# One layer of a selective-scan block with a box-window layer, on eight cores: VectorE's order in a slot, the masked decays on GpSimd, and the statistics' last steps moved to GpSimd

## The chip, the cores and the metric

The kernel runs on all 8 cores of one Trainium2 chip. Each core takes one image of the batch of eight, and no core waits for another. The metric is the time of the slowest core in microseconds, as a median over runs.

## The reference

Input: x of shape (8, 64, 64, 384), float32. Two layers, each with a group norm (32 groups) ahead and a residual add behind it. Cut to what matters:

```python
# layer 0, on gn(x), L = 4096 tokens per image, 12 heads of 64, state 16, chunks of 64
zxbcdt = xf @ W_in                                  # z | x,B,C | dt
dt  = softplus(dt_raw + dt_bias);  A = -exp(A_log)
xBC = silu(depthwise_conv3x3(xBC) + b_conv)         # 9 taps
y   = within-chunk term  (C B^T * decay matrix) (x dt)
    + state term         C * exp(cumsum) * state    # the state is carried from chunk to chunk
    + D * x
y   = layernorm(y) * gamma + beta
y   = (y * silu(z)) @ W_out;   x = x + y
# layer 1, on gn(x): box sums of 5 along the width and 20 along the channels
x = x + num / denum
```

## The kernel before

The image is taken as 8 tiles of 512 tokens (`TILES`), each tile as 4 slots of 128 tokens (`SUBS`), so that `walk_scan` calls `slot(t, u, i)` 32 times; s = 4t + i is the running number. Each engine has its own program, written out by hand in the order in which it issues, with semaphores between the engines; there is no planner. So an engine's order around the change is just the order of the lines in its `slot`, and a wait holds up all that stands behind it on that engine. While tile t is scanned, the projections, the convolution and the SiLU of tile t + 1 are made in between (`left` counts the tiles that remain, and this work is missing in the last tile; the x of tile t + 2 is projected in slot 3).

VectorE in one slot: statistics of y of the slot before (bn_stats on `y_sums`, L1392, and the aggregate, L1395, stand at the end of the slot's code), then added rows of the output (`add_half(1)`, which calls `add_out`, L1228 and L1233, in slots 0 and 2), masked B C products `bc_m`, `bc_scaled` and `x_dt` (L1347 to L1351), the mask product `mix` (L1360), `add_half(0)` in slots 1 and 3, the gain out of `ring` (L1363), the state step in two halves (L1368, L1382), the gate product (L1196), and between them the convolution's taps. The taps (L1173, 48 for three pairs of channel chunks in a tile, the first tap of each being ScalarE's) are dealt out to a slot's four places 0 to 3 by the table `CONV_PARTS[i][n]`, with entries (pair, from, to); `BCP` is the small convolution of B and C (L1216, L1219). `conv_part(3)` stands ahead of the second half of the state step, in slot 2 behind the gate product.

GpSimd in one slot: `ln_root` (the root of the variance, L427, and minus mean times root, L429), whose operands VectorE lays into `ln_vm` (L1399 the mean's sign, L1400 the variance plus epsilon, the guard), and then `mask_decays` of the next slot, two products of 128x768 (`a_hi`, `a_lo`, L440), from which TensorE makes the decay sums (`sum_decays_of`, L726). These sums are made in odd slots only: those of the slot itself and those of the next one.

ScalarE in one slot: exponents of the decay sums into `mix` (odd slots), normalised y (`y_norm`), the store of a projected chunk (`store_xbc`), `x_d`, the store of the C rows (`store_cs`), SiLU of z into `gate`, `y_scale` (`y_affine`), in slot 2 `x_high`, the spread of the state into `state_diag` (`spread_state`), and the SiLUs of finished channels. Nearly all of it is recorded at one line, L863, so one goes by the tiles' names.

TensorE in one slot: transposes (L707 to L713), in odd slots the last third of z (`z_proj(.., 2)`, L559), then decay sums, one chunk of the input projection (L522), `middle()` (z's first third or the first output projection, L570), transposed C rows (L757), `state_products` (L739), `y_transpose` (L578), a second chunk, D times x (L672), `late()` (z's second third or the second output projection), `mixed` (L689) and `of_state` (L679), with which `y_sums` is complete. `of_state` waits for `state_spread`, `mixed` for `mix_ready`; an output projection waits for the SiLU of z (`z_stored`) and for rows added before (`out_added`), since all share the bank `proj[1]`.

## Time and profile before

| | |
|---|---|
| median of 2 runs | 849.31 us (849.09 to 849.54) |
| the profiled execution | 850.28 us, span of its slowest core 848.5 us |
| spans of the eight cores | 844.0, 846.3, 844.7, 846.1, 842.8, 848.5, 847.8, 844.8 us |
| mean granted TensorE clock of the cores | 0.970 to 0.977 |
| busy: TensorE, VectorE, ScalarE, GpSimd | 748.3, 729.0, 562.1, 216.0 us |

The profile is that of the slowest core. The scan's 32 slots lie between some 105 and 705 us of the span, the second layer behind them. A busy share is an average over stages with different limits: it doesn't say what ends a slot. The granted clock is a share of full speed; it has two levels, 1.2 and 2.4 GHz.

### The profile page before, as it was taken

Reading aid. Unit: us, or ns where it says so; the run is one execution under the profiler, and the core shown is the slowest. Engines: PE = TensorE matmul, PEld = TensorE weight load, DVE = VectorE, ACT = ScalarE, POOL = GpSimd, SP = SyncE. Lnnn points to the kernel's source line nnn. Section 1 sums busy time; section 2 is a strip of 40 time slices with the busy share of each in tenths; the row PEclk is TensorE's granted clock in tenths of the full one; section 3 lists DMA queues with packets and bytes.
Section 4 is the critical chain, followed back from the end, with each engine's and each line's share of the span. In section 5 each row is a group of like instructions: output and inputs, shape, how many; then the busy total and the mean of one; then the engine's idle time right before and its main releaser. Section 6 shows DMA issues by size and latency. Waiting matters only on the chain. (4 is left out here: it accounts for less than half of the span.)

```text
span 848.5 us, 17181 instructions; the slowest of 8 cores (842.8 to 848.5 us)
## 1 busy us (share of the span) xinstructions
PE 748.3 (88%) x6768; PEld 619.5 (73%) x6768; DVE 729.0 (86%) x1167; ACT 562.1 (66%) x1155; POOL 216.0 (25%) x213
## 2 busy tenths in 40 slices
PE   0399598999999999999999999999989996799995
PEld 0254486778778777877787887778777775799995
DVE  4689499999999999999999899999995643389996
ACT  0264568786776777687775777786775761588884
POOL 2004632111112221111111132111113100155655
PEclk9999799999999999999998999999999998799998
DMA  8800000000000000000000000000000001011111
GB/s 248 267 1 1 0 1 2 2 20 2 20 2 20 15 5 20 1 21 1 20 1 20 1 20 20 1 20 2 19 2 20 21 2 41 10 56 51 63 58 65
DMA packets 17775, 24.66 MB, mean 29 GB/s; under 512 B 2816, under 2 KB 14240, under 8 KB 17312
## 3 DMA queue, kind: packets, MB, share of 16 engines
q1 hardware_dynamic: 17696, 23.57, 8.8%
q8 instruction: 54, 0.88, 0.4%
q14 instruction: 25, 0.20, 0.1%
HBM read 17.28 MB, written 6.29 MB: 28 GB/s over the span
## 5 line engine op out<-in xcount | busy, mean ns | idle before, releaser
L1173 DVE SCALAR_TENSOR_TENSOR conv_out<-conv_in,w_conv,conv_out 128x512 f32<-128x512 f32 x336 | 261.5, 842 | 2.2 <-ACT conv_out L863 2.2
L427 POOL TENSOR_TENSOR ln_rs<-ln_vm,minus_half 128x1 f32<-128x1 f32 x32 | 17.6, 549 | 468.3 <-DVE ln_vm L1400 468.3
L570 PE MATMUL proj<-gate,w_out 128*128 128x256 f32 x540 | 123.5, 383 | 2.1 <-DVE xb L1228 1.8
L570 PEld LDWEIGHTS proj<-gate,w_out 128*128 128x128 f32 x540 | 102.4, 192 | 17.1 <-issue 3.1
L863 ACT ACTIVATE gate<-proj 128x512 f32<-128x512 f32 x48 | 28.3, 590 | 72.9 <-PE proj L559 72.7
L863 ACT ACTIVATE y_affine<-turned,chan 128x128 f32<-128x128 f32 x192 | 70.0, 458 | 5.8 <-PE turned L578 5.8
L863 ACT ACTIVATE state_diag<-state 32x512 f32<-32x512 f32 x96 | 60.0, 625 | 11.2 <-DVE state L1368 10.5
L679 PE MATMUL y_sums<-state_diag,cs 96*64 96x384 f32 x256 | 48.4, 499 | 12.4 <-ACT state_diag L863 12.4
L863 ACT ACTIVATE x_d<-conv_out,d_chan 128x128 f32<-128x128 f32 x192 | 59.3, 391 | 0.0
L863 ACT ACTIVATE y<-y_sums,ln_rs 128x768 f32<-128x768 f32 x32 | 31.6, 989 | 38.4 <-issue 22.1
L559 PE MATMUL proj<-xz_hi,w_z_hi 128*128 128x256 f32 x288 | 54.4, 298 | 1.4 <-DVE xb L1228 1.4
L689 PEld LDWEIGHTS y_sums<-x_dt,mix 64*64 64x64 f32 x1536 | 47.3, 135 | 10.1 <-issue 5.1
L440 POOL TENSOR_TENSOR a_tri<-a_lo,upto_rel 128x768 fp32r<-128x768 f32 x32 | 54.1, 1689 | 0.0
L689 PE MATMUL y_sums<-x_dt,mix 64*64 64x64 f32 x1536 | 51.7, 220 | 2.5 <-DVE mix L1360 2.5
L440 POOL TENSOR_TENSOR a_tri<-a_hi,upto_rel 128x768 fp32r<-128x768 f32 x32 | 48.1, 1502 | 12.8 <-PE ring L726 12.7
L559 PE MATMUL proj<-xz_lo,w_z_hi 128*128 128x256 f32 x288 | 50.3, 284 | 0.0
L559 PE MATMUL proj<-xz_hi,w_z_lo 128*128 128x256 f32 x288 | 50.0, 282 | 0.0
L823 PE MATMUL turned<-xres,conv_out 128*128 128x128 f32 x384 | 49.3, 279 | 0.7 <-ACT conv_out L863 0.7
L863 ACT ACTIVATE conv_out<-proj 128x384 f32<-128x384 f32 x86 | 36.3, 493 | 19.8 <-PE proj L814 19.8
L863 ACT ACT_TABLE_LOAD x36 | 46.2, 1283 | 1.9 <-PEq L1508 1.3
L823 PEld LDWEIGHTS turned<-xres,conv_out 128*128 128x128 f32 x384 | 46.6, 196 | 0.9 <-issue 0.9
L559 PEld LDWEIGHTS proj<-xz_hi,w_z_hi 128*128 128x128 f32 x288 | 41.7, 192 | 6.3 <-issue 4.5
(178 smaller groups left out, 1724.8 us busy)
## 6 DMA issues: line engine op xcount, KB each, us to landing
xb<-in_x SPq DMA_DIRECT2D x8, 768.0 KB, 14.5
xres<-in_x SPq DMA_DIRECT2D x16, 384.0 KB, 3.9
out<-gate SPq DMA_DIRECT2D x32, 192.0 KB, 1.9
gate<-in_w_xbc SPq DMA_DIRECT2D x1, 1152.0 KB, 9.2
conv_out<-in_w_z SPq DMA_DIRECT2D x1, 1152.0 KB, 9.1
w_out<-in_w_out SPq DMA_DIRECT2D x1, 1152.0 KB, 10.2
xres<-in_band_c SPq DMA_DIRECT2D x1, 220.5 KB, 2.7
mix<-in_to_group SPq DMA_DIRECT2D x2, 48.0 KB, 7.6
```

Of the source, the lines that this page charges most:

```text
L427: e.tensor_tensor(ln_rs[:, 0:1], ln_vm[:, 0:1], minus_half[:, 0:1], ALU.pow).then_inc(y_rstd, 1)
L440: e.tensor_tensor(a_tri[:, part].rearrange("p (h l) -> p h l", h=HEADS), a.unsqueeze(2).to_broadcast([P, HEADS, CK]), upto_rel[:].unsqueez ...
L559: mm = e.matmul(proj[1][:, c * HALF:(c + 1) * HALF], w[:, k, (2 * q + c) * P:(2 * q + c + 1) * P], x[:, k], start=(n == 0 and k == 0), sto ...
L570: mm = e.matmul(proj[1][:, n * HALF:(n + 1) * HALF], w_out[:, k, m * P:(m + 1) * P], gate[:, h, k], start=(k == 0), stop=(k == ZC - 1))
L679: mm = e.matmul(y_sums[own, j, 0:HB], cs[:, j, own], state_diag[:, c, j], start=False, stop=True, tile_position=(0, c * CK), skip_group_ch ...
L689: e.matmul(y_sums[own, k // (HEADS // 2), at:at + HD], mix[own, s % 2, k * CK:(k + 1) * CK], x_dt[own, i % 2, k * HD:(k + 1) * HD], start= ...
L823: mm = e.matmul(turned[:, n, k * P:(k + 1) * P], src[:, i % 2, k * P:(k + 1) * P], band, start=True, stop=True)
L863: return e.activation(out, in_, func, **kw)
L1173: e.scalar_tensor_tensor(out=acc, in0=conv_in[:, c, dy:ROWS + dy, dx:dx + W], scalar=w_conv[:, c, tap:tap + 1], in1=acc, op0=ALU.mult, op1 ...
```

## The change

It does five things. (1) `CONV_PARTS` deals the taps otherwise: in slot 1, 6, 4 and 4 at places 1 to 3 instead of 8, 4 and 2; in slot 2, 4, 7 and 3 instead of 6, 5 and 3; in slot 3, the B/C convolution alone at place 1, then 3 and 3. The number of each slot stays. (2) VectorE takes the mask product ahead of the taps of place 1 in even slots; in odd slots the taps of place 1 come first and `add_half(0)` now stands ahead of the mask product. (3) The guard and the mean's sign leave VectorE: GpSimd adds epsilon, and makes minus mean times root as one operation with two steps. (4) GpSimd makes the first of the two masked decays of an even slot ahead of `ln_root`, as soon as `y_sums` is complete, and the second behind it. (5) TensorE makes the last third of z behind the slot's decay sums.

```diff
@@ -72,9 +72,9 @@
 
 CONV_PARTS = [
     [[], [(0, 0, 4)], [(0, 4, 10)], [(0, 10, 14)]],
-    [[], [(0, 14, TPP), (1, 0, 6)], [(1, 6, 10)], [(1, 10, 12)]],
-    [[], [(1, 12, TPP), (2, 0, 2)], [(2, 2, 7)], [(2, 7, 10)]],
-    [[], [(BCP, 0, TAPS), (2, 10, 13)], [(2, 13, TPP)], []],
+    [[], [(0, 14, TPP), (1, 0, 4)], [(1, 4, 8)], [(1, 8, 12)]],
+    [[], [(1, 12, TPP)], [(2, 0, 7)], [(2, 7, 10)]],
+    [[], [(BCP, 0, TAPS)], [(2, 10, 13)], [(2, 13, TPP)]],
 ]
 SILUS = [(), (0, 1), (2, 3), (BC, 4, 5)]
 IN_PROJ = [(1, (2, 3)), (1, (4, 5)), (1, (BC,)), (2, (0, 1))]
@@ -224,7 +224,7 @@
 
         ln_st = sb("ln_st", P, 2, 6)
         ln_mv = sb("ln_mv", P, 2)
-        ln_vm = sb("ln_vm", P, 2)
+        ln_vm = sb("ln_vm", P, 1)
         ln_rs = sb("ln_rs", P, 2)
         y_affine = sb("y_affine", P, ZC, P)
         a_dt = y_affine[:].rearrange("p c n -> p (c n)")[:, 0:NSUB * HEADS]
@@ -422,21 +422,24 @@
 
             def ln_root(sp):
 
+                e.wait_ge(y_stats, sp * 3 + 3)
+                e.wait_ge(y_normed, START + sp)
+                e.tensor_scalar(ln_vm[:], ln_mv[:, 1:2], EPS, None, ALU.add).then_inc(y_var, 1)
                 e.wait_ge(y_var, sp + 1)
-                e.wait_ge(y_normed, START + sp)
-                e.tensor_tensor(ln_rs[:, 0:1], ln_vm[:, 0:1], minus_half[:, 0:1], ALU.pow).then_inc(y_rstd, 1)
+                e.tensor_tensor(ln_rs[:, 0:1], ln_vm[:], minus_half[:, 0:1], ALU.pow).then_inc(y_rstd, 1)
                 e.wait_ge(y_rstd, START + sp * 2 + 1)
-                e.tensor_tensor(ln_rs[:, 1:2], ln_vm[:, 1:2], ln_rs[:, 0:1], ALU.mult).then_inc(y_rstd, 1)
+                e.tensor_scalar(ln_rs[:, 1:2], ln_mv[:, 0:1], ln_rs[:, 0:1], -1.0, ALU.mult, ALU.mult).then_inc(y_rstd, 1)
 
             root(0)
             e.wait_ge(consts_loaded, 16 * len(CONSTS))
             e.wait_ge(late_consts_loaded, 16 * len(LATE_CONSTS))
 
-            def mask_decays(n):
-
-                e.wait_ge(decay_summed, START + n)
-                for part, src in enumerate((a_hi[:].bitcast(F32), a_lo[:])):
-                    a = src[:, n * HEADS:(n + 1) * HEADS]
+            def mask_decays(n, parts=(0, 1)):
+
+                if 0 in parts:
+                    e.wait_ge(decay_summed, START + n)
+                for part in parts:
+                    a = (a_hi[:].bitcast(F32), a_lo[:])[part][:, n * HEADS:(n + 1) * HEADS]
                     e.tensor_tensor(a_tri[:, part].rearrange("p (h l) -> p h l", h=HEADS),
                                     a.unsqueeze(2).to_broadcast([P, HEADS, CK]),
                                     upto_rel[:].unsqueeze(1).to_broadcast([P, HEADS, CK]), ALU.mult).then_inc(a_tri_ready, 1)
@@ -454,10 +457,17 @@
 
             def slot(t, u, i, first=False, top=False, left=0):
                 s = t * SUBS + i
-                if not first:
+                if first:
+                    mask_decays(s + 1)
+                elif i % 2 == 0:
+                    e.wait_ge(y_summed, START + s)
+                    mask_decays(s + 1, (0,))
                     ln_root(s - 1)
-                if s + 1 < NSUB:
-                    mask_decays(s + 1)
+                    mask_decays(s + 1, (1,))
+                else:
+                    ln_root(s - 1)
+                    if s + 1 < NSUB:
+                        mask_decays(s + 1)
 
             walk_scan(slot)
             ln_root(NSUB - 1)
@@ -714,9 +724,6 @@
                                   tile_position=(i * Q, c * CK), skip_group_check=True)
                 mm.then_inc(x_transposed, 1)
 
-                if i % 2 == 1:
-                    z_proj(t, i // 2, 2, t * 4 if i == 3 or top else t * 4 - 2)
-
 
                 def sum_decays_of(block):
 
@@ -746,6 +753,8 @@
                 if i % 2 == 1 or first:
                     e.wait_ge(state_gain, s)
                     sum_decays_of(s)
+                if i % 2 == 1:
+                    z_proj(t, i // 2, 2, t * 4 if i == 3 or top else t * 4 - 2)
                 if chunks == (BC,):
                     bc_proj(t + off)
                 elif chunks:
@@ -1352,13 +1361,16 @@
                                 turned[:, :, 0:HB].rearrange("p n (h d) -> p n h d", d=HD),
                                 dt[:, at:at + HEADS].rearrange("p (n h) -> p n h", n=2).unsqueeze(3).to_broadcast([P, 2, HEADS // 2, HD]),
                                 ALU.mult).then_inc(x_transposed_read, 1)
-                conv_part(1)
+                if i % 2 == 1:
+                    conv_part(1)
+                    add_half(0)
 
                 e.wait_ge(x_transposed_read, START + s + 1)
                 e.wait_ge(decay_exps_ready, s + 1)
                 v = mix[:, s % 2].rearrange("p (h l) -> p h l", h=HEADS)
                 e.tensor_tensor(v, v, bc_m[:].unsqueeze(1).to_broadcast([P, HEADS, CK]), ALU.mult).then_inc(mix_ready, 1)
-                add_half(0)
+                if i % 2 == 0:
+                    conv_part(1)
                 e.wait_ge(state_product, START + s + 1)
                 e.tensor_tensor(gained[:], ring_banks[0:SG, :, 0:SJ * P].rearrange("p c (j d) -> p c j d", j=SJ),
                                 pair_mask[:].unsqueeze(1).unsqueeze(1).to_broadcast([SG, 2, SJ, P]), ALU.mult).then_inc(state_gain, 1)
@@ -1392,12 +1404,8 @@
                     e.bn_stats(ln_st[:, n], y_sums[:, n, 0:HB]).then_inc(y_stats, 1)
 
                 e.wait_ge(y_stats, s * 3 + 2)
+                e.wait_ge(y_rstd, START + s * 2)
                 e.bn_aggr(ln_mv[:], ln_st[:].rearrange("p n s -> p (n s)")).then_inc(y_stats, 1)
-                e.wait_ge(y_stats, s * 3 + 3)
-
-                e.wait_ge(y_rstd, START + s * 2)
-                e.tensor_scalar(ln_vm[:, 1:2], ln_mv[:, 0:1], -1.0, None, ALU.mult)
-                e.tensor_scalar(ln_vm[:, 0:1], ln_mv[:, 1:2], EPS, None, ALU.add).then_inc(y_var, 1)
 
             walk_scan(slot)
             end = TILES
```

## Rows read from the trace of the kernel before

**Rows 1.** The head of the page

```profile
span 848.5 us, 17181 instructions; the slowest of 8 cores (842.8 to 848.5 us)
```

**Rows 2.** Two tiles of the scan: us, busy us of each engine, clock, DMA

```profile
215.94:292.11 76.17, 72.47 (x701) 59.70 (x702) 74.30 (x132) 56.53 (x117) 15.36 (x16) 1.00 0.05 12
292.11:369.79 77.68, 73.94 (x701) 61.17 (x702) 74.36 (x133) 56.30 (x117) 15.37 (x16) 0.98 0.04 11
```

**Rows 3.** Waits from 120 to 620 us: us in total, times, longest

```profile
PE y_sums L679 <- ACT state_diag L863: 12.0, 8, 1.6
...
DVE ln_st L1392 <- PE y_sums L679: 7.2, 8, 1.8
PE turned L578 <- ACT cs L863: 5.6, 7, 1.2
...
PE ring L726 <- POOL a_tri L440: 1.6, 1, 1.6
```

**Rows 4.** VectorE in slot 2 of a tile: start us, us, operation

```profile
292.11 1.03 DVE L1392 BATCH_NORM_STATS2 ln_st<-y_sums 128x6 f32<-128x384 f32 x2 [0.67 <-PE y_sums L679]
293.18 0.21 DVE L1395 BATCH_NORM_AGGREGATE ln_mv<-ln_st 128x2 f32<-128x12 f32 x1
...
293.49 0.14 DVE L1400 TENSOR_SCALAR ln_vm<-ln_mv 128x1 f32<-128x1 f32 x1
...
294.94 0.95 DVE L1351 TENSOR_TENSOR x_dt<-turned,dt 128x768 f32<-128x768 f32 x1
295.80 5.27 DVE L1173 SCALAR_TENSOR_TENSOR conv_out<-conv_in,w_conv,conv_out 128x512 f32<-128x512 f32 x6
301.00 0.94 DVE L1360 TENSOR_TENSOR mix<-mix,bc_m 128x768 f32<-128x768 f32 x1
...
302.57 0.61 DVE L1368 SCALAR_TENSOR_TENSOR state<-state,e_all,gained 96x128 f32<-96x128 f32 x2
```

**Rows 5.** GpSimd in the same slot

```profile
293.72 0.55 POOL L427 TENSOR_TENSOR ln_rs<-ln_vm,minus_half 128x1 f32<-128x1 f32 x1 [16.58 <-DVE ln_vm L1400]
294.34 0.19 POOL L429 TENSOR_TENSOR ln_rs<-ln_vm,ln_rs 128x1 f32<-128x1 f32 x1
294.48 1.48 POOL L440 TENSOR_TENSOR a_tri<-a_hi,upto_rel 128x768 fp32r<-128x768 f32 x1
295.92 1.96 POOL L440 TENSOR_TENSOR a_tri<-a_lo,upto_rel 128x768 fp32r<-128x768 f32 x1
```

**Rows 6.** ScalarE in the same slot

```profile
294.62 0.99 ACT L863 ACTIVATE y<-y_sums,ln_rs 128x768 f32<-128x768 f32 x1 [2.22 <-issue]
...
300.93 1.51 ACT L863 ACTIVATE x_hi<-xb 128x1536 fp32r<-128x1536 f32 x1
303.22 1.91 ACT L863 ACTIVATE state_diag<-state 32x512 f32<-32x512 f32 x3 [0.79 <-DVE state L1368]
```

**Rows 7.** TensorE at the end of the same slot

```profile
305.18 1.51 PE L679 MATMUL y_sums<-state_diag,cs 96*64 96x384 f32 x8 [1.57 <-ACT state_diag L863]
```

**Rows 8.** Slot 1, ahead of it: VectorE

```profile
273.91 7.75 DVE L1173 SCALAR_TENSOR_TENSOR conv_out<-conv_in,w_conv,conv_out 128x512 f32<-128x512 f32 x8
...
283.89 0.67 DVE L1363 TENSOR_TENSOR gained<-ring,pair_mask 96x512 f32<-96x512 f32 x1
...
285.13 4.05 DVE L1173 SCALAR_TENSOR_TENSOR conv_out<-conv_in,w_conv,conv_out 128x512 f32<-128x512 f32 x6
...
290.50 0.95 DVE L1196 TENSOR_TENSOR gate<-gate,y_affine 128x768 f32<-128x768 f32 x1
```

**Rows 9.** TensorE in slot 1, where the first output projection has ended

```profile
280.82 0.38 PE L757 MATMUL turned<-ident,bc_scaled 128*96 128x128 f32 x2
```

**Rows 10.** TensorE in slot 3 of the seventh tile

```profile
630.76 4.51 PE L570 MATMUL proj<-gate,w_out 128*128 128x256 f32 x12 [1.79 <-DVE xb L1228]
```

**Rows 11.** VectorE in slot 0 of the last tile

```profile
642.11 2.29 DVE L1360 TENSOR_TENSOR mix<-mix,bc_m 128x768 f32<-128x768 f32 x1
```

**Rows 12.** The chain that ended last, slot 3 of the last tile: start us, us

```profile
685.37 0.70 PE ring L726 x4
```

## The prediction

> **What bounds the kernel now.** I read the page's head first, for the span and the spread of the cores: 848.5 us on the slowest, 842.8 on the fastest [rows 1]. Then the stretches by tile: outside a tile that lost clock, one tile of the scan takes 76.2 us, with VectorE busy 74.3 and TensorE 72.5 [rows 2]. Neither has 5% to spare, so no share of busy time settles which of them ends a tile. The reader should see that and go on to the waits: in 500 us TensorE waited 12.0 us in eight places for the spread state, and VectorE 7.2 us in eight places for `y_sums` [rows 3]. The two hold each other up in turn, at different slots.
>
> The timeline of one tile says where. I call a tile's four slots 0 to 3, and T the moment at which VectorE takes the statistics of slot 1's sums (292.11, after a 0.67 us wait for TensorE) [rows 4]. From T the chain is VectorE's: x_dt, six taps, mask product, gain, state step, over at 303.18; ScalarE, which waited 0.79 us for that, spreads the state until 305.13 [rows 6]; and TensorE, idle for 1.57 us, begins the state's products at 305.18 = T + 13.07 [rows 7]. From there TensorE runs with hardly a gap over a whole tile until the next T, and in slots 1 and 3 VectorE waits for it. So a tile is 13.07 us of VectorE and ScalarE plus 63.1 of TensorE. Only what shortens the first part, or lengthens either, moves the time; VectorE's work in slots 0 and 3 is covered by its own idle time. Longer stalls have a second price: the tile whose clock was 0.98 took 77.68 us instead of 76.17 with the same 701 matmuls [rows 2].
>
> **The change, slot 2 (six tiles, the first to the sixth).** Before the state step stand 4 taps instead of 6, at 0.66 us each (five follow on one another without a gap in the 5.27 us group but for one that is stretched, below), so 1.3 us. The guard and the sign leave VectorE: from the aggregate's start at 293.18 to 293.55, where L1400 has been issued and the next begins, is 0.37 us; without the wait and the two operations I take 0.12, so 0.25 saved [rows 4]. The masked decays now cost VectorE less: today the six taps take 5.20 us where six times 0.66 is 3.98, since the second of them stands still while GpSimd does the second mask (1.96 us long instead of 1.48, because it first waits itself) [rows 4, 5]. The first mask runs beside products that read PSUM and stretches nothing.
>
> The Trainium skill, SBUF — State Buffer, in the section SBUF: two separate sides, says that a GpSimd operation and a VectorE operation with two SBUF inputs take the shared pair of ports in turn, each for its whole length. It speaks against putting the mask product right behind x_dt, and the trace agrees: in the last tile, where no taps stand between, that product took 2.29 us [rows 11] instead of 0.94 [rows 4].
>
> After the change the first mask starts at T and ends at T + 1.45, beside statistics that read PSUM. The guard then waits for nothing else: 0.27 us with its hand-over, then the root with 0.63 and the sign with 0.28, so the second mask runs from about T + 2.7 to T + 4.1. The product arrives at T + 3.5, waits 0.5 and is done at T + 4.9; four taps, gain and state step (0.70 + 0.61) end at T + 8.9 instead of 11.07. In the worst case, the full 1.35 of the last tile, at T + 9.8.
>
> That 2.1 us is not what the tile gains, for ScalarE becomes next late. It reaches the spread by its own order: normalised y starts at 294.62, and x_hi ends at 302.44, 7.82 later [rows 6]. The normalisation waits for GpSimd. The operations that GpSimd gains are not in the trace: the nearest rows are 0.19 us for a product of one column and 0.55 for the root [rows 5]. I take 0.19, being elementwise on the same column, for each; the ends are 0.19 and 0.55. With the first mask ahead of them the normalisation comes at T + 2.6, against 2.51 now. Then the spread starts at T + 10.4, and TensorE at T + 12.3: 0.77 less. Six times: -4.6 us.
>
> The Trainium skill, GPSIMD Engine Reference, in its Key points, calls VectorE structurally about twice as fast elementwise. Were each of the two twice L1400's 0.14 us, the normalisation would come 0.18 later in each even slot, an estimate by that page; the row of 0.19 is used here.
>
> **Slot 1 (six tiles with an output product to add).** Two taps move from ahead of the added rows to behind the state step, and the added rows now stand before the mask product. Today VectorE fills the time with 8 taps until 281.6 [rows 8]; with 6 it is through at some 279.2 and waits for the first output projection, which ends at 281.0 (the next TensorE instruction begins at 280.82, 0.15 before its predecessor is drained) [rows 9]. From there the same adds, statistics and mask product as now (281.6 to 283.89, 2.3 us) bring the gain at 283.5, state step and gain 1.24, then 8 taps instead of 6: the stretch from 285.13 to the end of the gate product, 291.4, starts at about 284.9 and grows by 1.3 [rows 8]. VectorE is ready for the statistics at 292.6 instead of 292.11, because TensorE's sums are there at 292.05. So its cover, the 0.67 us wait, is gone and 0.5 us over: +0.5 for six tiles, +3.0 us. Slot 3 has the same shape, but its small B/C taps are not thinned out and VectorE waits there for more than 1 us today: nothing.
>
> **Slot 0.** TensorE waits for the stored C rows behind the normalised y: 5.6 us in seven places [rows 3]. A normalisation that is 0.1 later adds that, and it goes under slot 1's lateness; in the last tile's two even slots it shows: +0.2.
>
> **TensorE's order.** The third part of z now follows the decay sums in odd slots, at no cost of its own. What queues behind: ScalarE's SiLU of z, and on ScalarE the exponents, normalised y and x_d, all 0.70 us later. They are covered by the projection of the next chunk on TensorE, where there is one. Where none is left (slot 3 of the seventh tile, both odd slots of the last) the sums, 0.70 us on the chain that ended last [rows 12], have covered the SiLU that the output projection needs, and no longer do: +1.4 for the last tile. In exchange the first tile's decay sums come before the z part, which shrinks a 1.6 us wait for GpSimd's masks [rows 3]; with one state stall in its slot 1, -2.5 in all.
>
> **Seventh tile.** There is no x_hi left to make in slot 2, so ScalarE is free and the state step's full 2 us come through: -2.0. In slot 3 TensorE waited 1.79 for the added rows [rows 10]; these now come before the mask product and three taps: -1.8 + 0.7 = -1.1.
>
> **Sum.** -4.6 + 3.0 + 0.2 + 1.4 - 2.5 - 2.0 - 1.1 = -5.6 us. The clock: one lost stretch costs 1.5 us [rows 2], the slowest core stands 5.7 above the fastest [rows 1], and its stretches follow slot 2's stall; shorter stalls should spare some: 0 to -5.7, I take -2.5. Together -8.1. The profiled execution took 850.3 us (its span and 1.8 around it) and would take 842.2; the median of the runs shown is 1.0 lower, so 841.2.
>
> **Rivals.**
> *ScalarE isn't late* (more gain). If ScalarE's order has room, because its waits between y and x_hi shrink as well, the state products start when TensorE has done the mixed ones, T + 11.1, and if slot 1 stays covered too: -2.0 + 0.1 in six tiles is -11.4, with the other terms (-4.0) and the clock's full 5.7: 828 us. For it: the 2.1 us that VectorE gives. Against it: x_hi's end at 302.44.
> *The statistics chain gets the bound* (slower). First mask, guard, root and sign now stand in one queue on GpSimd, and everything of slots 0 and 2 hangs behind them. If guard and sign cost 0.55 each and the first mask is held 0.3 by the gate product, normalised y is 1.0 later than I take it. Price: 1.0 in slot 2 and 0.7 in slot 0 of six tiles, 2.0 in the last: +12.2, and no clock back: 856 us. It decides from 0.8 us of lateness on, where slot 2's gain is eaten.
> *Waits only change places.* Slot 1's lateness doubles to 1.0 and the clock gives nothing: -5.6 + 3.0, or 847, and with a first tile that gives nothing, 849.
>
> **Chances.** Forecast 0.62 (835 to 848: slot 1 covered and all clock back, or both GpSimd operations at 0.55 and no clock), ScalarE not late 0.10, statistics chain 0.13, waits change places 0.15. A measurement of this kernel tells about 2% from no change, 832.3 and 866.3 us. The range 834 to 855 leaves out the first rival and half of the second, 0.17. Faster by over 2%: 0.10; within: 0.88; slower: 0.02, the second rival at both its ends and more.
>
> **What would show it.** In slot 2 of a middle tile: normalised y within 2.7 us of the statistics' start, no wait of ScalarE for the state step, the state products 12.3 after T, and TensorE's wait there some 1 us. In slot 1: VectorE waiting some 2 us for the first output projection ahead of the added rows and none ahead of the statistics. In the last tile's odd slots: 0.8 us of TensorE's idle time ahead of the output projection. Tiles at full clock of 75.9 us. I am wrong if one of the new GpSimd operations takes much over 0.2 us, or if full-clock tiles are under 75 or over 76.5.

## The result, and the profile after

| | before | after |
|---|---|---|
| median (runs) | 848.72 us (10) | 851.13 us (12) |
| ratio, 95% interval | | 1.0028 (1.0019 to 1.0038) |
| the profiled execution | 850.28 us | 851.20 us |
| median of the eight cores' spans | 845.4 us | 847.7 us |
| a tile at full clock, median over tiles and cores | 76.16 us (39 tiles) | 76.37 us (46 tiles) |

The forecast was 841.2, 8 us faster. The changed kernel is 2.4 us slower, inside the range, with the wrong sign. The last row of the table is the statistics' start in slot 1 to that of the next tile, over the first six tiles, where the granted clock was 1.00; it is the steadiest measure of this kernel (all 46 lie between 76.32 and 76.42) and carries the readings below. An execution can fall into a slower state, as one of the changed kernel's 12 did with 884.31 us; the ratios here and below leave such executions out.

The head of the page (the printed profile) of the changed kernel:

```profile
span 849.4 us, 17164 instructions; the slowest of 8 cores (846.9 to 849.4 us)
```

One tile of it, from T to T of the next (us, busy us of each engine with its instructions, granted clock, DMA), which answers to [rows 2]:

```profile
296.19:372.57 76.38, 72.38 (x703) 59.74 (x701) 73.08 (x125) 56.44 (x117) 16.41 (x21) 1.00 0.04 12
```

VectorE is busy 1.2 us less, and the tile is 0.2 longer. The waits from 120 to 620 us say where it went (total, times, longest), against [rows 3]:

```profile
PE turned L588 <- ACT cs L872: 18.0, 14, 2.8
...
DVE xb L1237 <- PE proj L580: 13.8, 6, 2.3
...
PE y_sums L689 <- ACT state_diag L872: 5.7, 5, 1.1
```

The wait for the spread state fell from 12.0 to 5.7 us, as intended; the wait for the stored C rows, behind normalised y, rose from 5.6 to 18.0.

VectorE in slot 2 after the change, against [rows 4]; T is 296.19:

```profile
296.19 1.02 DVE L1404 BATCH_NORM_STATS2 ln_st<-y_sums 128x6 f32<-128x384 f32 x2
...
299.70 1.48 DVE L1371 TENSOR_TENSOR mix<-mix,bc_m 128x768 f32<-128x768 f32 x1
301.10 2.73 DVE L1182 SCALAR_TENSOR_TENSOR conv_out<-conv_in,w_conv,conv_out 128x512 f32<-128x512 f32 x4
...
304.46 0.61 DVE L1380 SCALAR_TENSOR_TENSOR state<-state,e_all,gained 96x128 f32<-96x128 f32 x2
```

GpSimd in the same slot, against [rows 5]:

```profile
295.93 1.68 POOL L443 TENSOR_TENSOR a_tri<-a_hi,upto_rel 128x768 fp32r<-128x768 f32 x1 [16.65 <-PE y_sums L689]
297.69 0.22 POOL L427 TENSOR_SCALAR ln_vm<-ln_mv 128x1 f32<-128x1 f32 x1
298.00 0.57 POOL L429 TENSOR_TENSOR ln_rs<-ln_vm,minus_half 128x1 f32<-128x1 f32 x1
298.66 0.27 POOL L431 TENSOR_SCALAR ln_rs<-ln_mv,ln_rs 128x1 f32<-128x1 f32 x1
298.89 1.48 POOL L443 TENSOR_TENSOR a_tri<-a_lo,upto_rel 128x768 fp32r<-128x768 f32 x1
```

ScalarE and TensorE, against [rows 6, 7]:

```profile
299.01 1.00 ACT L872 ACTIVATE y<-y_sums,ln_rs 128x768 f32<-128x768 f32 x1 [2.82 <-issue]
...
305.36 1.51 ACT L872 ACTIVATE x_hi<-xb 128x1536 fp32r<-128x1536 f32 x1
306.73 1.90 ACT L872 ACTIVATE state_diag<-state 32x512 f32<-32x512 f32 x3
```

```profile
308.68 1.51 PE L689 MATMUL y_sums<-state_diag,cs 96*64 96x384 f32 x8 [1.14 <-ACT state_diag L872]
```

The state step ends at T + 8.9, ScalarE goes from x_hi into the spread without a wait, and TensorE begins at T + 12.49 after 1.14 us idle. Normalised y comes at T + 2.82.

Then slot 0. TensorE ahead of the transposed y, in the fourth column the wait for the C rows:

```profile
340.88 0.33 PE L588 MATMUL turned<-ident,y 128*128 128x128 f32 x1 [1.42 <-ACT cs L872]
```

And VectorE in slot 1, against [rows 8]:

```profile
352.33 6.51 DVE L1182 SCALAR_TENSOR_TENSOR conv_out<-conv_in,w_conv,conv_out 128x512 f32<-128x512 f32 x6
361.14 0.76 DVE L1237 TENSOR_TENSOR xb<-proj,xres 128x256 f32<-128x256 f32 x2 [2.30 <-PE proj L580]
...
365.01 5.38 DVE L1182 SCALAR_TENSOR_TENSOR conv_out<-conv_in,w_conv,conv_out 128x512 f32<-128x512 f32 x8
...
372.57 1.02 DVE L1404 BATCH_NORM_STATS2 ln_st<-y_sums 128x6 f32<-128x384 f32 x2
```

It waits 2.30 us for the first output projection and not at all for the sums: it is there 0.35 us after them (they end at 372.22, worked out from TensorE's last state product). I added up a full-clock tile by TensorE's ends of the state products: slot 2 gave 0.62 us, slot 0 took 0.41, slots 1 and 3 took 0.11 together, and VectorE's lateness at T took 0.30. Sum +0.20.

### The profile page after: what moved, and what is told of

The parts are those of the page before. It is cut to its first block, busy times and chain, and to the rows that moved or that the text cites. A ratio compares the mean times of both kernels' runs of the same rounds, so it can differ in the third digit from the quotient of the medians.

```text
span 849.4 us, 17164 instructions; the slowest of 8 cores (846.9 to 849.4 us)
## 1 busy us (share of the span) xinstructions
PE 746.4 (88%) x6768; PEld 618.9 (73%) x6768; DVE 716.6 (84%) x1103; ACT 562.4 (66%) x1155; POOL 227.2 (27%) x245
## 4 chain that ended last, share of the span: by engine, by line
PE 54%; issue 22%; ACT 11%; DVE 6%; POOL 3%; DMA 2%; SPq 1%; DVEq 0%; POOLq 0%; ACTq 0%
PE proj L580 9%; PE proj L569 7%; PE turned L832 5%; PE proj L532 5%; PE ring L733 3%; PE y_sums L689 3%; PE ring L842 3%; PE y_sums L842 3%; ACT x_d L872 2%; ACT conv_out L872 2%; PE y_sums L699 2%; DMA xb<-in_x 2%; PE proj L519 2%; DVE conv_out L1182 2%; ACT y_affine L872 2%
## 5 line engine op out<-in xcount | busy, mean ns | idle before, releaser
L1182 DVE SCALAR_TENSOR_TENSOR conv_out<-conv_in,w_conv,conv_out 128x512 f32<-128x512 f32 x336 | 245.5, 797 | 0.0
L580 PE MATMUL proj<-gate,w_out 128*128 128x256 f32 x540 | 121.7, 379 | 2.4 <-issue 2.4
L443 POOL TENSOR_TENSOR a_tri<-a_hi,upto_rel 128x768 fp32r<-128x768 f32 x32 | 51.9, 1623 | 223.5 <-PE y_sums L689 216.1
L427 POOL TENSOR_SCALAR ln_vm<-ln_mv 128x1 f32<-128x1 f32 x32 | 7.1, 222 | 244.1 <-DVE ln_mv L1408 242.8
L569 PE MATMUL proj<-xz_hi,w_z_hi 128*128 128x256 f32 x288 | 52.6, 292 | 1.5 <-DVE xb L1237 1.5
L443 POOL TENSOR_TENSOR a_tri<-a_lo,upto_rel 128x768 fp32r<-128x768 f32 x32 | 51.0, 1594 | 0.0
```

The costliest lines, as they stand in the source:

```text
L443: e.tensor_tensor(a_tri[:, part].rearrange("p (h l) -> p h l", h=HEADS), a.unsqueeze(2).to_broadcast([P, HEADS, CK]), upto_rel[:].unsqueez ...
L569: mm = e.matmul(proj[1][:, c * HALF:(c + 1) * HALF], w[:, k, (2 * q + c) * P:(2 * q + c + 1) * P], x[:, k], start=(n == 0 and k == 0), sto ...
L580: mm = e.matmul(proj[1][:, n * HALF:(n + 1) * HALF], w_out[:, k, m * P:(m + 1) * P], gate[:, h, k], start=(k == 0), stop=(k == ZC - 1))
L1182: e.scalar_tensor_tensor(out=acc, in0=conv_in[:, c, dy:ROWS + dy, dx:dx + W], scalar=w_conv[:, c, tap:tap + 1], in1=acc, op0=ALU.mult, op1 ...
```

## Experiments

The expectations of the first two sets speak of a queue theory. It was my reading of the profile after: the change loses because everything that GpSimd now does ahead of normalised y stands in one queue. Labels with a_ undo one part of the changed kernel; b_ and mask_ do one part alone; the rest are versions of my own. In the sets of b_z to d_full and of b_guard to e_best the intervals are wider than most of the effects, so the readings there rest on the profiled execution: the full-clock tile and the median span of the eight cores. The median span holds what the clock cost too; the tile doesn't. In a diff `...` stands for lines left out.

| run | full-clock tile | median span | time, ratio to before on that chip |
|---|---|---|---|
| before | 76.16 | 845.4 | |
| after | 76.37 | 847.7 | 1.0028 |
| a_z_back | 76.28 | 846.3 | 849.5, 1.0001 (0.9990 to 1.0012) |
| a_odd_back | 76.17 | 849.2 | 852.4, 1.0033 (1.0017 to 1.0049) |
| a_guard_back | 75.63 | 843.7 | 849.6, 1.0005 (0.9987 to 1.0023) |
| a_masks_back | 77.09 | 856.2 | 862.5, 1.0156 (1.0133 to 1.0179) |
| a_first_back | 76.37 | 846.0 | 852.3, 0.9975 (0.9853 to 1.0098) |
| b_z | 76.25 | 848.7 | 857.6, 1.0067 (0.9962 to 1.0173) |
| b_even | 76.39 | 845.4 | 849.8 of 2 runs, no interval |
| b_guard | 76.67 | 845.1 | 854.1, 0.9977 (0.9902 to 1.0052) |
| mask alone (b_mask) | 75.23 | 836.6 | 846.6 of 2 runs, 0.9886 (0.9641 to 1.0131) |
| mask alone (mask_again) | 75.23 | 836.3 | 839.3, 0.9896 (0.9864 to 0.9928) |
| mask_even | 75.23 | 835.6 | 840.7, 0.9902 (0.9870 to 0.9935) |
| mask_odd | 75.53 | 840.3 | 844.8, 0.9961 (0.9935 to 0.9987) |
| d_spread | 75.34 | 839.9 | 847.3, 0.9935 (0.9904 to 0.9967) |
| d_full | 73.48 | 826.9 | 839.0 of 3 runs, 0.9797 (0.9661 to 0.9934) |
| e_best | 73.46 | 825.1 | 835.6 of 2 runs, no interval |
| mask_spread_taps | 73.78 | 826.1 | 829.6, 0.9769 (0.9740 to 0.9798) |

**Undoing one part.** a_z_back: the z part ahead of the decay sums again.

```diff
+                if i % 2 == 1:
+                    z_proj(t, i // 2, 2, t * 4 if i == 3 or top else t * 4 - 2)
...
                 def sum_decays_of(block):
...
-                if i % 2 == 1:
-                    z_proj(t, i // 2, 2, t * 4 if i == 3 or top else t * 4 - 2)
```

> The changed kernel with the last third of z back ahead of the decay sums. Queue theory (the loss comes from what was put into waiting chains): the output projection's 0.80 us of idle time in three odd slots shrinks to 0.1, -2.1 us, and in the first tile ScalarE is 0.7 us earlier where TensorE waits 2.8 and 2.1 us for the stored C rows, another -1: 848 us against 851.1 for the changed kernel. Clock theory (the loss is the longer stretch of low clock behind the scan, 17.1 against 13.7 us): within 0.7 us of 851.1, and the scan no shorter.

1.6 us come back where 3.1 were expected, of them 0.70 in each odd slot of the last tile (statistics to statistics 19.85 to 19.15, 18.95 to 18.25). That much the prediction had foreseen; slot 3 of the seventh tile, the third odd slot, gives nothing back.

a_guard_back: guard and sign on VectorE again, the early mask kept.

```diff
-                e.tensor_scalar(ln_vm[:], ln_mv[:, 1:2], EPS, None, ALU.add).then_inc(y_var, 1)
...
-                e.tensor_scalar(ln_rs[:, 1:2], ln_mv[:, 0:1], ln_rs[:, 0:1], -1.0, ALU.mult, ALU.mult).then_inc(y_rstd, 1)
+                e.tensor_tensor(ln_rs[:, 1:2], ln_vm[:, 1:2], ln_rs[:, 0:1], ALU.mult).then_inc(y_rstd, 1)
...
+                e.tensor_scalar(ln_vm[:, 1:2], ln_mv[:, 0:1], -1.0, None, ALU.mult)
+                e.tensor_scalar(ln_vm[:, 0:1], ln_mv[:, 1:2], EPS, None, ALU.add).then_inc(y_var, 1)
```

The last two lines are VectorE's, the others GpSimd's.

> The changed kernel with guard and sign back on VectorE; the first mask still ahead of the root. Queue theory: normalised y comes at 2.5 us after the statistics' start in slot 0 instead of 2.92 and at 2.5 instead of 2.82 in slot 2, TensorE's wait in slot 0 goes from 1.40 to 1.0, the state products to 12.2: -0.7 us a tile, 846 us; the 0.25 us that VectorE takes up again costs nothing. Rival (VectorE's own work bounds the tile): 0.25 us in four slots of a tile, +1 us a tile, 857 us.

The full-clock tile fell by 0.74. The time came out some 4 us longer than I expected: on that chip 16 of the 48 tiles had lost some clock.

a_odd_back: odd slots' order, and the taps of slots 1 and 3, as before.

```diff
-    [[], [(0, 14, TPP), (1, 0, 4)], [(1, 4, 8)], [(1, 8, 12)]],
+    [[], [(0, 14, TPP), (1, 0, 6)], [(1, 6, 10)], [(1, 10, 12)]],
...
-                    add_half(0)
...
+                add_half(0)
```

> The changed kernel with odd slots as before: 8 taps ahead in slot 1, mask product ahead of the added rows. Queue theory: VectorE no longer waits 2.3 us for the first output projection and is at the statistics of slot 1 before TensorE's sums are, so -0.3 us a tile in six tiles; in slot 3 of the seventh tile the late output projection waits 1.8 us for the added rows again, +1: 850 us. Rival (slot 1's 22.8 us instead of 21.1 is this idle time in full): -1.7 us a tile, 840 us.

The tile is 0.20 us shorter. The time didn't follow, with 28 of 48 tiles in lost clock; odd slots are a small loss, not the place of a large one.

a_masks_back: both masks behind the root again.

```diff
-                elif i % 2 == 0:
-                    e.wait_ge(y_summed, START + s)
-                    mask_decays(s + 1, (0,))
-                    ln_root(s - 1)
-                    mask_decays(s + 1, (1,))
                 else:
                     ln_root(s - 1)
```

> The changed kernel with both masked decays of even slots behind the root again; guard and sign stay on GpSimd. Queue theory: the guard no longer stands behind the first mask, normalised y comes 0.25 us earlier in every even slot, TensorE's wait for the stored C rows in slot 0 shrinks from 1.40 to 1.15, the state products in slot 2 come 12.25 after the statistics' start instead of 12.49; VectorE's mask product waits longer but ScalarE still decides: -0.5 us a tile, 848 us. Rival (the early mask is what makes the state step early enough): the state step now ends later than x_hi, ScalarE waits for it, and the tile is no shorter: 851 us or more.

A miss, and the most telling of the four: 0.72 us longer per tile and 11 us in all, where the rival had "851 us or more". Six tiles of 0.72 are 4.3 of these; 33 of the 48 tiles had lost some clock, which accounts for much of the rest. Normalised y did come sooner (T + 2.68), and the state products with it (T + 12.31 instead of 12.45), but VectorE's slot 2 took 19.56 us instead of 18.49, and at the end of slot 3 it takes the statistics 1.1 us after TensorE's sums. Its product, its taps, and GpSimd's masks in slot 2:

```profile
301.30 1.34 DVE L1366 TENSOR_TENSOR mix<-mix,bc_m 128x768 f32<-128x768 f32 x1
302.56 3.94 DVE L1177 SCALAR_TENSOR_TENSOR conv_out<-conv_in,w_conv,conv_out 128x512 f32<-128x512 f32 x4
...
300.34 1.48 POOL L443 TENSOR_TENSOR a_tri<-a_hi,upto_rel 128x768 fp32r<-128x768 f32 x1
301.78 2.19 POOL L443 TENSOR_TENSOR a_tri<-a_lo,upto_rel 128x768 fp32r<-128x768 f32 x1
```

The product and the first tap each stand still while a mask runs (the product 0.4 over its 0.94, four taps 1.2 over theirs), and the second mask stands 0.7 for the product.

**One part alone.** b_z: the kernel before with the z part behind the sums.

> The kernel before with one part of the change alone: the last third of z behind the decay sums. Queue theory: 0.7 us of idle time ahead of the output projection in three odd slots, +2.1, and the first tile's slot 1, where ScalarE comes 0.7 later to the rows that TensorE waits for, less what the earlier decay sums give: 851 us against 849 for before. Rival (the first tile's wait for GpSimd's masks shrinks by its 1.6 us, as the prediction had it): 849 us or less.

Tile +0.09; first tile's slot 1 19.50 instead of 18.97 (3.4 us of it at half the clock), last tile +0.70 per odd slot. Its gain in the first tile, on which I had counted, isn't there.

b_even: the kernel before with the even slots' order and the taps of slot 2.

```diff
-                conv_part(1)
+                if i % 2 == 1:
+                    conv_part(1)
...
+                if i % 2 == 0:
+                    conv_part(1)
                 add_half(0)
```

> The kernel before with the even slots' order alone: mask product ahead of the taps, and slot 2 dealt out as 4, 7 and 3 taps. The statistics, masks, z and odd slots are as before. Queue theory: normalised y stays at 2.5 us after the statistics, the state step ends at 10.2 instead of 11.07, ScalarE's x_hi at 10.3, the state products start at 12.25 instead of 13.07; VectorE's wait in slot 3, 1.4 us, still covers what its mask product waits for: tiles at full clock of 75.35 us instead of 76.16, 842 us in all. Rival (VectorE bounds the tile already): tiles of 76 us or more, 849.

The state products start at T + 12.14, 0.93 sooner, and the tile is 0.23 longer. VectorE in slot 2 and at the end of slot 3 (T is 292.72):

```profile
296.52 2.29 DVE L1361 TENSOR_TENSOR mix<-mix,bc_m 128x768 f32<-128x768 f32 x1
298.74 2.73 DVE L1173 SCALAR_TENSOR_TENSOR conv_out<-conv_in,w_conv,conv_out 128x512 f32<-128x512 f32 x4
...
329.29 0.95 DVE L1196 TENSOR_TENSOR gate<-gate,y_affine 128x768 f32<-128x768 f32 x1
330.16 1.02 DVE L1395 BATCH_NORM_STATS2 ln_st<-y_sums 128x6 f32<-128x384 f32 x2
```

```profile
330.46 0.49 PE L546 MATMUL ring<-bc,c_sel 128*128 128x128 f32 x2 [0.53 <-ACT conv_out L863]
```

The product stands still for 1.35 us, a whole mask. From T on VectorE has no idle time in slots 2, 3 and 0, so its time is the tile's: these three slots take 0.28 us more than before, and TensorE gives its 0.93 us back in new waits in slot 3. The rival in which VectorE binds was right.

b_guard: guard and sign on GpSimd alone, the reverse of the edit of a_guard_back on the kernel before.

> The kernel before with guard and mean's sign on GpSimd alone. Theory (GpSimd makes these two some 0.4 us slower in all; in slot 2 that hides behind the wait of ScalarE for the state step, in slot 0 it is on the path to the stored C rows): normalised y 2.85 to 2.95 us behind the statistics' start instead of 2.50, tile at full clock 76.5 us, time 849.3 + 2.5 = 852. Rival (the lateness in the changed kernel comes from the first mask standing ahead of the root, not from the two steps): normalised y at 2.6 or less, tile 76.2, time as before.

Tile +0.51, foreseen +0.3; but normalised y is only 0.17 to 0.19 later (T + 2.69 in slot 2), and slots 2, 3 and 0 pass it on. GpSimd's own steps:

```profile
297.46 0.22 POOL L427 TENSOR_SCALAR ln_vm<-ln_mv 128x1 f32<-128x1 f32 x1 [15.90 <-DVE ln_mv L1398]
297.77 0.57 POOL L429 TENSOR_TENSOR ln_rs<-ln_vm,minus_half 128x1 f32<-128x1 f32 x1
298.44 0.26 POOL L431 TENSOR_SCALAR ln_rs<-ln_mv,ln_rs 128x1 f32<-128x1 f32 x1
```

So of the 0.32 us (slot 2) and 0.43 us (slot 0) in the changed kernel, about half is the two steps and the rest their standing behind the first mask, which ends 1.42 and 1.52 us after the statistics' start while the aggregate is ready after 1.3. With the guard on VectorE the mask is done before the root could start.

b_mask and mask_again: the kernel before with nothing but the first mask of even slots ahead of the root.

```diff
-                if s + 1 < NSUB:
-                    mask_decays(s + 1)
...
+                elif i % 2 == 0:
+                    e.wait_ge(y_summed, START + s)
+                    mask_decays(s + 1, (0,))
+                    ln_root(s - 1)
+                    mask_decays(s + 1, (1,))
...
```

> The kernel before with the first masked decay of even slots made ahead of the root, alone. Theory (one tap and not the mask product stands still behind GpSimd, and only for the second mask): normalised y stays at 2.50 us, the state step of slot 2 ends 0.5 us sooner (10.6 instead of 11.07), TensorE starts the state products 0.5 sooner, tile at full clock 75.7 us, time 849.3 - 3 = 846. Rival (VectorE pays the same stall one operation later, or the first mask holds normalised y up): state step at 11.0 and tile 76.1 to 76.5, time 849 to 851.

> The kernel before with the first masked decay of even slots ahead of the root, alone, once more on a chip of its own. Theory: full-clock tile 75.23 us as seen, ratio 0.990 (849.3 to 841). Rival (the 8.8 us between the cores' spans were a luck of the clock): ratio 0.994 to 0.997, six tiles of 0.93 us.

Both profiles give 75.23 us per tile, 0.93 less than before, and the time is 1.0% lower, 9.4 us. One part of the change, alone, gives more than I had forecast of the whole. The 9.1 us of the median span are six tiles of 0.93, 1.2 in slot 2 of the seventh, and the 2.35 us that the middle of the scan had lost to lower clock and here loses no more. GpSimd, VectorE and TensorE in slot 2 (T is 289.43):

```profile
289.48 1.47 POOL L441 TENSOR_TENSOR a_tri<-a_hi,upto_rel 128x768 fp32r<-128x768 f32 x1 [14.57 <-PE y_sums L687]
291.03 0.55 POOL L427 TENSOR_TENSOR ln_rs<-ln_vm,minus_half 128x1 f32<-128x1 f32 x1
...
291.80 1.48 POOL L441 TENSOR_TENSOR a_tri<-a_lo,upto_rel 128x768 fp32r<-128x768 f32 x1
```

```profile
293.11 4.06 DVE L1181 SCALAR_TENSOR_TENSOR conv_out<-conv_in,w_conv,conv_out 128x512 f32<-128x512 f32 x6
...
298.67 0.61 DVE L1376 SCALAR_TENSOR_TENSOR state<-state,e_all,gained 96x128 f32<-96x128 f32 x2
```

```profile
301.57 1.51 PE L687 MATMUL y_sums<-state_diag,cs 96*64 96x384 f32 x8 [1.12 <-ACT state_diag L871]
```

The second mask ends at 293.28, before a product or tap with two inputs in SBUF is waiting: six taps take 4.06 us instead of 5.20 [rows 4]. In the tile around it, VectorE's busy time is 2 us lower than in [rows 2], with the same work:

```profile
289.43:364.66 75.23, 72.41 (x701) 59.70 (x702) 72.35 (x133) 56.41 (x117) 15.40 (x16) 1.00 0.04 12
```

The Trainium skill, SBUF — State Buffer, in the section SBUF: two separate sides, says that of a GpSimd operation and a VectorE operation with two SBUF inputs, whichever starts first holds the pair of ports that they share for its whole length. The runs agree from both sides: 1.35 us over its own length for a product that meets a whole mask (b_even), and none in mask_even, where the product stands in the same place but the mask has gone.

mask_even and mask_odd: the early mask with one half of VectorE's reordering each.

> The kernel before with the early first mask and with the changed order and taps of even slots (mask product ahead of the taps, 4 taps less 2 in slot 2), odd slots as before. Theory (VectorE's order in even slots costs what is still unexplained, since the product stands still behind the second mask where a tap of half the length would): full-clock tile 75.6 us. Rival (the order of odd slots costs it: two taps behind the state step, next to statistics that VectorE then takes late): tile at 75.2 or less, the state step of slot 2 ending 1.2 us sooner than 9.85.

> The kernel before with the early first mask and with the changed order and taps of odd slots (rows added ahead of the mask product, two taps less ahead of it), even slots as before. Theory (odd slots are harmless): full-clock tile 75.2 us. Rival (they cost the unexplained part): tile 75.6, VectorE waiting about 2 us for the first output projection ahead of the added rows and none ahead of the statistics of slot 1.

Even slots: nothing, 75.23; the theory fell. The state step ends 1.20 us sooner (T + 8.65) and TensorE starts where it did (T + 12.14), since ScalarE's order is what is late. Odd slots: +0.30, the rival. VectorE in slot 1 of mask_odd:

```profile
356.23 0.76 DVE L1236 TENSOR_TENSOR xb<-proj,xres 128x256 f32<-128x256 f32 x2 [1.56 <-PE proj L578]
...
367.64 1.02 DVE L1403 BATCH_NORM_STATS2 ln_st<-y_sums 128x6 f32<-128x384 f32 x2
```

a_first_back: the changed kernel with the first tile's slot 1 as before, taps and z part.

```diff
-                        for pair, lo, hi in CONV_PARTS[i][n]:
+                        for pair, lo, hi in (FIRST_TILE_SLOT_1 if top and i == 1 else CONV_PARTS[i])[n]:
```

> The changed kernel, but slot 1 of the first tile deals its taps as before (8 ahead of the mask product, 4, 2) and makes its z part ahead of the decay sums. Theory (two taps pushed behind the state step cost 1.14 us there, the z order 0.53, since no output projection is waited for in the first tile): statistics of slot 0 to statistics of slot 1 of the first tile take 18.97 us at full clock instead of 20.8, every other stage stays, the core's span is 1.9 us shorter than the changed kernel's, so about 849.2. Rival (the early masks or the statistics' steps on GpSimd lengthen the first tile): that stretch stays at 20.5 or more and the time at 851.

That slot takes 18.79 us instead of 20.83 (the latter at 0.92 of the clock), and the median span is 1.7 shorter. The other runs split it: 18.97 as before and 20.11 with the two taps behind the state step (a_z_back, d_spread and mask_odd alike), both on cores at full clock; with the z part as well, 20.83, and no core of that kernel held its clock there. Cores that all spent 6.8 us of the slot at half the clock give the same split, without that difference: 19.92 before, 21.22 with the taps (a_z_back), 21.93 with the z part as well. VectorE there in the changed kernel, on the slowest core, one of these:

```profile
134.21 0.69 DVE L1375 TENSOR_TENSOR gained<-ring,pair_mask 96x512 f32<-96x512 f32 x1 [3.13 <-PE ring L746]
...
135.46 5.38 DVE L1182 SCALAR_TENSOR_TENSOR conv_out<-conv_in,w_conv,conv_out 128x512 f32<-128x512 f32 x8
```

In the first tile no output projection is waited for; VectorE waits behind the product instead (2.0 us on most cores), and eight taps, not six, come after that.

**Versions.** d_spread: the changed kernel with guard, sign and z part as before and the spread ahead of x_hi. d_full: that, with two first taps of ScalarE ahead of normalised y in slot 0 and two taps moved from slot 2 to slot 1. e_best: d_full with the first tile dealt on its own.

```diff
+                spread_state(s)
                 if i == 2 and left > 1:
                     x_high(t + 2)
-                spread_state(s)
```

> The changed kernel with guard and sign on VectorE, z ahead of the sums, and ScalarE's spread of the state ahead of x_hi in slot 2. Queue theory with ScalarE as the cap on slot 2: the spread starts at 8.7 us after the statistics instead of 10.2, the state products at 11.2 instead of 12.1. Whether it is worth that depends on VectorE's cover in slot 3, which is 0.1 us in the kernel with guard and sign back: if VectorE is next late there, its statistics come 0.8 us behind TensorE's sums and the tile stays at 75.5, 848 us; if not, 74.7 and 842 us.

> As d_spread, with ScalarE's two first taps of the next tile ahead of normalised y in slot 0, and two taps of VectorE moved from slot 2 into slot 1's wait for the output projection (14 taps in slot 1's table become 16, 12 in slot 2's). Queue theory: TensorE's wait for the stored C rows in slot 0 (0.98) goes, VectorE has 1.3 us more in slot 3 and uses its 2.4 us wait in slot 1; tiles of 73.8 to 74.3 us, 836 us. Rival (VectorE's total work is the bound, wherever its taps stand): 75.5 us a tile, 848 us.

> The changed kernel with guard, sign and z part as before, the spread ahead of x_hi, ScalarE's two first taps ahead of normalised y in slot 0, two taps moved from slot 2 to slot 1, and in the first tile slots 1 and 2 dealt without that move and slot 1 as before. Theory: full-clock tiles of 73.4 us as in the same kernel without the first tile's own order, and the first tile's slot 1 at 18.97 us at full clock instead of 20.3, so a span of 828.6 and a time of 830 to 832 against 849.3, ratio 0.978. Rival (the clock takes back what the shorter tiles give): tiles with lost clock in the middle, time over 838.

d_spread: state products at T + 10.92, 1.53 sooner than after, yet the tile only 0.3 below a_guard_back, because VectorE is 1.1 late at the end of slot 3. d_full removes that too: 73.48. e_best has the same tile and a first slot 1 of 18.98; whether it beats d_full in time is open.

mask_spread_taps: the kernel before with the early mask, the spread ahead of x_hi, the first taps ahead of y, and, but for the first tile, two taps from slot 2 to slot 1. No reordering of VectorE.

```diff
-    [[], [(0, 14, TPP), (1, 0, 6)], [(1, 6, 10)], [(1, 10, 12)]],
-    [[], [(1, 12, TPP), (2, 0, 2)], [(2, 2, 7)], [(2, 7, 10)]],
+    [[], [(0, 14, TPP), (1, 0, 6)], [(1, 6, 10)], [(1, 10, 14)]],
+    [[], [(1, 14, TPP), (2, 0, 2)], [(2, 2, 7)], [(2, 7, 10)]],
...
```

> The kernel before with the early first mask, the spread ahead of x_hi on ScalarE, its two first taps ahead of normalised y in slot 0, and outside the first tile two taps moved from slot 2 to slot 1; VectorE's order, guard, sign and z part as before. Theory (ScalarE's and VectorE's next lateness is taken away together, and the reordering of VectorE is not needed): full-clock tile 73.5 us, cores 825 us, ratio 0.977. Rival (the reordering is what lets the spread start at 8.8 behind the statistics, and without it the state step ends at 9 or later): tile 74 to 74.5, ratio 0.983.

73.78 us per tile and 2.3% faster than before: it beats both kernels by some 20 us. e_best, which is this kernel plus VectorE's changed order and the taps of slot 3 that go with it, has 73.46: with ScalarE's spread out of the way the reordering is worth 0.32 per tile. ScalarE and TensorE at T + 8.8 and T + 10.9 (T is 288.88), TensorE without a wait:

```profile
297.68 1.89 ACT L872 ACTIVATE state_diag<-state 32x512 f32<-32x512 f32 x3
299.60 1.49 ACT L872 ACTIVATE x_hi<-xb 128x1536 fp32r<-128x1536 f32 x1
```

```profile
299.81 1.51 PE L688 MATMUL y_sums<-state_diag,cs 96*64 96x384 f32 x8
```

## Why the prediction was wrong

In the full-clock tile, from 76.16 before to 76.37 after, the parts, put in one behind the other, are worth: early mask -0.93, even slots 0.00, odd slots +0.30, z part +0.10, guard and sign +0.74. Mask, even and odd slots are from the runs of the last set, guard and sign from a_guard_back, and the z part is what is left (measured alone +0.09). These sizes hold for this order only: the parts touch the same chain. Alone on the kernel before, guard and sign cost 0.51 and the even slots' order 0.23; taken out of the changed kernel, the early mask is worth 0.72 and the odd slots' order costs 0.20.

Term by term, in us (measured: mean of the eight cores in the profiled executions, after minus before, lost clock included):

| stretch | forecast | measured |
|---|---|---|
| up to the first slot's statistics | 0 | -0.61 |
| first tile, slot 1 | -2.5 | +1.68 |
| six tiles: slot 2, slot 1, slot 0 | -4.6, +3.0, 0 | -0.77 (at full clock +1.2: -3.7, +1.8, +2.5, and +0.7 in slots 1 and 3) |
| seventh tile, slots 2 and 3 | -2.0, -1.1 | -0.87, -0.55 (the latter +0.19 at full clock) |
| last tile | +1.6 | +2.48 |
| behind the scan | 0 | +1.09 |
| sum, and with the clock | -5.6, -8.1 | +2.45 |

The measured time lies inside the stated range, and the full-clock tile of 76.37 inside the bounds, 75 and 76.5, outside which I had said I would be wrong. These bounds held the kernel before as well (76.16), so they couldn't tell a gain from a loss.

**Right: slot 2.** State step at T + 8.9 (forecast 8.9), no wait of ScalarE, TensorE's start at T + 12.45 in the median tile (12.3), its wait 1.1 (1). The term was -0.77 per tile and measured -0.62; the difference is normalised y at 2.82 instead of 2.6. But I credited it to the tap count and the order. Without guard and sign TensorE starts at T + 12.14 with the early mask alone, with the order alone (b_even), and with both (mask_even): either takes the state step out of ScalarE's way, and ScalarE sets the rest. The order alone pays for it, as the product then stands a whole mask and VectorE is late in slot 3; the mask alone doesn't.

**Right: slot 1.** The wait for the first output projection was 2.3 us (forecast some 2), none ahead of the statistics, VectorE 0.35 late (0.5). +3.0 forecast; the lateness is +0.30 per tile, +1.8, and TensorE's slots 1 and 3 are 0.11 longer.

**Failed: slot 0.** The step was "A normalisation that is 0.1 later adds that, and it goes under slot 1's lateness". Both halves failed. It is 0.43 later (2.93 us after the statistics' start instead of 2.50), because guard and sign take 0.22 and 0.27 us with some 0.1 of hand-over, and the guard stands behind the first mask. And it doesn't hide: VectorE's slot 1 hangs on TensorE's first output projection, so what TensorE loses in slot 0 moves the start of slot 1's chain, and the 0.3 of that chain come on top. +0.41 per tile where I had nothing, 2.5 us. With guard and sign back on VectorE (a_guard_back) the state products of slot 0 are back where they were before. Normalised y there, before (the statistics start at 330.83) and after (at 332.81):

```profile
333.33 1.00 ACT L863 ACTIVATE y<-y_sums,ln_rs 128x768 f32<-128x768 f32 x1 [1.82 <-POOL ln_rs L429]
```

```profile
335.74 1.00 ACT L872 ACTIVATE y<-y_sums,ln_rs 128x768 f32<-128x768 f32 x1 [2.24 <-POOL ln_rs L431]
```

**Failed: the first tile,** "-2.5 in all". Slot 1 went up by 1.9 on most cores, and by 2.0 between cores with the same lost clock. I had costed the two taps behind the state step where an output projection is waited for, and the first tile has none: 1.14. The wait for GpSimd's masks did shrink from 1.6 to 0.66 us, but ScalarE's normalised y stands behind the SiLU of the z part that now comes later, and TensorE waits for the C rows 2.77 us instead of 1.16. That is the largest miss of all, over 4 us.

**Failed: the seventh tile,** -2.0 and -1.1. Slot 2 gave 0.87, slot 3 took 0.19. In slot 2 the state step's gain did reach TensorE, as forecast (state products 1.8 us sooner, after 11.25 us instead of 13.06), but VectorE takes the statistics at the slot's end only 0.87 sooner: it works through slots 2 and 3 without a gap. In slot 3 the wait of 1.79 for the added rows went, and this came (TensorE, the changed kernel):

```profile
619.54 1.32 PE L580 MATMUL proj<-gate,w_out 128*128 128x256 f32 x5 [0.79 <-issue]
...
635.84 0.49 PE L556 MATMUL ring<-bc,c_sel 128*128 128x128 f32 x2 [1.43 <-ACT conv_out L872]
```

I had read VectorE's idle time there on the slowest core, which lost clock in that very slot. VectorE of the kernel before on core 0, at full clock, has none, as its last rows of slot 3 show:

```profile
632.17 0.95 DVE L1196 TENSOR_TENSOR gate<-gate,y_affine 128x768 f32<-128x768 f32 x1
633.03 1.02 DVE L1392 BATCH_NORM_STATS2 ln_st<-y_sums 128x6 f32<-128x384 f32 x2
```

The same mistake stands in the opening: "in slots 1 and 3 VectorE waits for it". At full clock VectorE waits in slots 0 and 1 only (0.37 and 0.67); over slots 2 and 3 it works without a gap. So TensorE's gains in slot 2 are worth only what VectorE also gives there.

**Right: the last tile's z order.** 0.80 us idle ahead of the output projection in three odd slots, 0.70 each on the path in the last tile. The guard adds 0.3 to 0.4 in even slots there, forecast 0.1 each.

**Failed: the clock,** -2.5. The middle of the scan lost 2.35 us of TensorE's time to lower clock before (mean of the cores, weighted by the missing share) and 0.00 after, as hoped; behind the scan it rose from 10.98 to 13.24. That the change spared the middle isn't shown: a_first_back, with the same tiles on another chip, lost 2.29 there. Over the whole core it is 22.9 against 23.9. Why the tail loses more stays open: a_first_back has 11.15 there.

Of the rivals, the statistics chain was nearest in mechanism and too dear in size: it priced normalised y 1.0 us later than I had taken it, and it was 0.2 later in slot 2 and 0.3 in slot 0 (guard and sign back: -0.74 per tile, about 4.5 us). "Waits only change places" came nearest in time, 847 to 849, but its mechanism, a slot 1 that is 1.0 late, isn't what happened.

## What to carry to other kernels

Check each edit's cover in every tile kind, above all in the first and the last, and on a core that held full clock in that stretch; idle time read in a stretch of lower clock is not cover. When a change bundles a move off an engine with a reordering, look first for the part that ends standing still: here a 1.5 us GpSimd product placed beside PSUM readers gave 0.93 us per tile, and moving two 0.15 us operations to GpSimd took 0.74 of them back. A late step on a loop that passes from engine to engine doesn't hide under another lateness of the same loop; here the two added. And set the bounds that would prove you wrong so that the kernel before lies outside them.

## What the hardware showed beyond that

- A VectorE product or tap with both inputs in SBUF that meets a GpSimd product of 128x768 waits for its end (0.96 in mask_even becomes 2.29 us in b_even), and a mask that starts beside a running tap or product waits too (1.48 becomes 1.96 in [rows 5] and 2.19 in a_masks_back). The busy time counts this: 74.30 and 72.35 us per tile for the same VectorE work, with and without.
- One-column steps on GpSimd took 0.22 (add), 0.57 (power) and 0.27 us (multiply, two steps), each with some 0.1 before the next; VectorE took 0.14 for the add, and 0.15 for the mean's sign, a multiply with one step. The Trainium skill, GPSIMD Engine Reference, in its Key points, has VectorE structurally about twice as fast elementwise; for the one operation that both made, the add, the rows give 1.6.
- Stretches of lower granted clock move with the kernel's phase and the chip. Before, they were at half of full speed, 7 on eight cores between slot 3 and slot 25 of the scan; in the changed kernel and in the four kernels of the last set there were none. In a_guard_back and a_odd_back, on another chip, a third and more than half of the tiles held such stretches, and the clock granted in them was 0.81 of full speed, neither of the two levels named at the start.
